# The residual of an attention block added to the output projection by float32 transposes

## The edit

The eight products of the halves become four transposes of the unsplit float32 `xTf`, which accumulate on the projection. Since `xTf` has to live until the projection of its item, it gets two buffers by the item's parity, and `qkf` becomes a tile of its own. ScalarE's write of `xTf` waits for the projection that last read this buffer (`s_wo`); VectorE's split no longer waits for it. The float32r identity goes.

```diff
-        ident_r = sb("ident_r", [P, P], F32R)
...
-        xTf = sb("xTf", [P, NC, S])
+        xTf = sb("xTf", [P, 2, NC, S])
...
-        qkf = xTf
+        qkf = sb("qkf", [P, 2, S])
...
                             for c in range(NC):
-                                for a in (0, 1):
-                                    last = mm(M0[:, t, c * P:(c + 1) * P], xT[:, 1 - par, a, c, t * P:(t + 1) * P],
-                                              ident_r[:], start=False, stop=(c == NC - 1 and a == 1))
+                                last = mm(M0[:, t, c * P:(c + 1) * P], xTf[:, 1 - par, c, t * P:(t + 1) * P],
+                                          ident[:], start=False, stop=(c == NC - 1), is_transpose=True)
...
                 for c in range(NC):
-                    if not (isinstance(i, int) and i == 0) and c == 0:
-                        act.wait_ge(s_qhl, i * 2)
-                    act.activation(xTf[:, c], M1[:, c], ident_f, bias=cur[:, par, 2 + c:3 + c],
+                    if not (isinstance(i, int) and i < 2) and c == 0:
+                        act.wait_ge(s_wo, i - 1)
+                    act.activation(xTf[:, par, c], M1[:, c], ident_f, bias=cur[:, par, 2 + c:3 + c],
                                    scale=cur[:, par, c:c + 1]).then_inc(s_xTf, 1)
 
             def qk_evac(i, c, M):
                 act.wait_ge(s_qk, i * 2 + c + 1)
-                if c > 0:
+                if c > 0 or not (isinstance(i, int) and i == 0):
                     act.wait_ge(s_qhl, i * 2 + c)
-                else:
-                    act.wait_ge(s_xhl, i + 1)
...
-                dve.tensor_copy(xT[:, par, 0], xTf[:]).then_inc(s_xhi, 1)
+                dve.tensor_copy(xT[:, par, 0], xTf[:, par]).then_inc(s_xhi, 1)
                 dve.wait_ge(s_xhi, i + 1)
-                dve.tensor_tensor(xT[:, par, 1], xTf[:], xT[:, par, 0].bitcast(F32), ALU.subtract).then_inc(s_xhl, 1)
+                dve.tensor_tensor(xT[:, par, 1], xTf[:, par], xT[:, par, 0].bitcast(F32), ALU.subtract).then_inc(s_xhl, 1)
...
-                link(dve.tensor_copy(ident_b[:], ident[:]))
-                dve.tensor_copy(ident_r[:], ident[:]).then_inc(s_split, 1)
+                dve.tensor_copy(ident_b[:], ident[:]).then_inc(s_split, 1)
...
                     if nxt and h == AT_DVE["x split"]:
-                        if post:
-                            dve.wait_ge(s_wo, i)
                         x_split(i + 1, 1 - par)
```

## What the kernel has to compute

```python
x = _ln(src) * (1.0 + scale) + shift
q, k, v = heads(x @ Wq + bq), heads(x @ Wk + bk), heads(x @ Wv + bv)
scores = q @ k.T / sqrt(16) + attention_bias
scores = where(src_mask, -inf, scores)
ctx = softmax(scores) @ v
x = x + (ctx @ Wo + bo)          # here
h = _ln(x) * g2 + beta2
x = x + gelu2(h @ W1 + b1) @ W2 + b2
# then a stencil over (token, channel) with two grids, scaled by dt, and a maximum with 0
```

## The kernel as it stood

| | before |
|---|---|
| median of 3 runs | 1478.05 us (1477.92 to 1479.91) |
| the profiled execution, its own time | 1478.45 us |
| span of the profiled execution | 1476.7 us |
| mean granted TensorE clock | 0.981 |
| TensorE matmul busy | 1370.7 us (93%) |
| TensorE weight load busy (overlaps matmul) | 1196.9 us (81%) |
| ScalarE busy | 1075.4 us (73%) |
| VectorE busy | 1028.5 us (70%) |
| GpSimd busy | 877.1 us (59%) |

### Profiler output for the unedited kernel

The page is one execution under the profiler, slowest core; times in us unless marked ns, Lnnn a source line. Parts: engine busy times, 40 slices in busy tenths (PEclk is TensorE's granted clock), DMA queues, the critical chain, the costliest instruction groups (busy, mean ns, idle before and its releaser), DMA issues. The chain is left out here.

```text
span 1476.7 us, 41031 instructions
## 1 busy us (share of the span) xinstructions
PE 1370.7 (93%) x11824; PEld 1196.9 (81%) x11824; DVE 1028.5 (70%) x3787; ACT 1075.4 (73%) x3236; POOL 877.1 (59%) x1002
## 2 busy tenths in 40 slices
PE   3779999999999999999999999999999999999973
PEld 3558888888888888888888888888888888888863
DVE  5667677777777776777777777777777777777642
ACT  1557777777787777778777777877877787787741
POOL 2005666666566666656666665666666566666566
PEclk9789999999999999999999999999999999999997
DMA  8355554456555455556545555644555565455500
GB/s 245 108 151 137 158 151 134 132 157 152 156 158 148 133 133 158 155 152 163 146 133 139 152 159 145 170 142 131 142 149 160 143 172 140 136 142 144 152 8 14
DMA packets 231015, 210.46 MB, mean 143 GB/s; under 512 B 29536, under 2 KB 230400, under 8 KB 230912
## 3 DMA queue, kind: packets, MB, share of 16 engines
q1 hardware_dynamic: 230912, 209.47, 51.4%
HBM read 150.68 MB, written 8.39 MB: 108 GB/s over the span
## 5 line engine op out<-in xcount | busy, mean ns | idle before, releaser
L749 ACT ACTIVATE Pb<-bias,nmax 128x256 f32<-128x256 f32 x1024 | 511.2, 504 | 176.1 <-DVE nmax L969 153.7
L969 DVE CUSTOM_DVE_ANT_0 bias<-pS,bias 128x256 f32<-128x256 f32 x1024 | 388.9, 419 | 113.2 <-PE pS L511 84.3
L521 PE MATMUL pT<-ident,Pb 128*128 128x128 f32 x2048 | 311.2, 275 | 6.8 <-DVE PT L850 3.2
L510 PE MATMUL pS<-Ks,Qs 128*128 128x256 f32 x1024 | 303.2, 355 | 13.8 <-DMA Ks<-qk 10.4
L511 PE MATMUL pS<-mneg,ident_b 128*128 128x256 bf16 x1024 | 273.1, 285 | 0.0
L510 PEld LDWEIGHTS pS<-Ks,Qs 128*128 128x128 f32 x1024 | 201.2, 196 | 68.1 <-issue 29.1
L521 PEld LDWEIGHTS pT<-ident,Pb 128*128 128x128 f32 x2048 | 238.9, 141 | 13.8 <-ACT PT L724 5.2
L478 PE MATMUL M<-hT,w_hl 128*128 128x256 f32 x1536 | 212.6, 288 | 3.2 <-DVE hT L1028 2.0
L478 PE MATMUL M<-w_hl,g_hl 128*128 128x256 f32 x1536 | 206.2, 287 | 4.6 <-POOL g_hl L430 4.6
L724 ACT ACTIVATE PT<-pT 128x512 f32<-128x512 f32 x352 | 205.1, 583 | 0.0
L749 ACT ACTIVATION_READ_ACCUMULATOR Pb<-bias,nmax 128x1 f32 x1024 | 197.8, 193 | 0.0
(11 more groups left out here) (137 smaller groups left out, 2343.4 us busy)
## 6 DMA issues: line engine op xcount, KB each, us to landing
bias<-fside SPq DMA_DIRECT2D x256, 512.0 KB, 4.7
Qs<-qk SPq DMA_DIRECT2D x384, 64.0 KB, 2.7
Ks<-qk SPq DMA_DIRECT2D x384, 64.0 KB, 2.6
src<-x SPq DMA_DIRECT2D x32, 256.0 KB, 4.9
out<-u SPq DMA_DIRECT2D x32, 256.0 KB, 4.9
mask_w<-mask SPq DMA_DIRECT2D x32, 64.0 KB, 4.4
PT<-W SPq DMA_DIRECT2D x1, 1024.0 KB, 10.0
grids<-B_grid SPq DMA_DIRECT2D x3, 256.0 KB, 6.0
```

The lines of the kernel that those rows point to most:

```text
L510: mm(pS[n % 2][:, t, :], Qs[:, hd // 2, t * P:(t + 1) * P], Ks[:, hd, :], start=True, stop=False)
L521: last = nc.tensor.transpose(pT[n % 2][:, k, t * P:(t + 1) * P], Pb[:, n % P_RING, t, k * P:(k + 1) * P], ident[:])
L749: act.activation(Pb[:, n % P_RING, t], bias[:, n // GROUP % 2, n % GROUP, t], ACT.Exp, scale=-1.0, bias=nmax[:, n, t:t + 1], accum_out=sum ...
L969: dve.tensor_tensor_reduce(out=bias[:, n // GROUP % 2, n % GROUP, t], in0=pS[n % 2][:, t], in1=bias[:, n // GROUP % 2, n % GROUP, t], scal ...
```

## Timing with the edit

The edit saved 0.97% of the run time.

| | before | after |
|---|---|---|
| median, us | 1478.43 (1477.92 to 1479.91, 4 runs) | 1464.60 (1463.37 to 1465.57, 4 runs) |
| ratio | | 0.9903, 95% interval 0.989 to 0.9915 |
| the profiled execution, its own time, us | 1478.45 | 1465.57 |
| span of the profiled execution, us | 1476.7 | 1463.8 |

The kernel became faster by 13.8 us, about 0.9%. The direction was forecast; the size was not: 24 us were expected, and 1464.6 us lies just above the range of 1449 to 1464 us.

The account below looks back on a forecast made before the run. The prediction took TensorE to bound the kernel: 0.81 us saved per item, 25.9 us over 32 items, less about 2 us for a bubble and waits, gave 1478 - 24 = 1454 us, with 1449 to 1464 us in 8 cases of 10.

Parts of the forecast that it names:

- TensorE's order sets the time: Whole kernel: TensorE's matmuls busy 1370.7 of 1476.7 us, so the whole saving lies in its own order, which sets the end.
- nothing came back as a new wait: Behind the projection: scores, VectorE's minimum and second norm begin earlier by the same amount, so little returns as a new wait.
- The accumulating transposes issue as one record per call: At the projection: if they issued as two records per call instead, eight remain and the time stays near 1478 us.
- ScalarE's write of the next item's transposed input: Its moved wait for the projection is already over; in the slower case it holds ScalarE some 0.3 us per item, 1488 us.
- the sum's price of the two kinds: Residual at the projection: eight products 1.16 us, four transposes 0.35 us; 0.81 us back per item, 25.9 us for 32.
- The 2 us that the prediction took off for a bubble: At the projection: about 2 us off the gain for float32 products and transposes alternating twice per item and waits on ScalarE.

## Looking back

### Why the prediction was right in direction and wrong in size

The main cause of the measured gain is that four instructions of 128 columns per item leave TensorE's order; that the remaining four are of another kind adds nothing. A 128-column product with the identity takes 0.11 us there, and a float32 transpose takes the same; four fewer per item shorten the item by 0.44 us, from 42.97 to 42.53 us, and 0.44 x 31 = 13.6 us, for the 31 periods between 32 projections, is nearly all of the measured 13.8 us. The kernel with the old products, but only those of the high halves, four instead of eight, took 1465.2 us, the time of the changed kernel (1464.6 us); the changed kernel with its four transposes issued twice took 1478.5 us, the time of the kernel before (1478.4 us). The block from the first pass of the projection to the mask product behind the residual took 1.85 us with the residual left out, 2.30 us with four instructions of either kind, and 2.73 or 2.74 us with eight.

What held. TensorE's order sets the time here: the item shortens by what leaves this order at the projection, and nothing came back as a new wait. TensorE does wait elsewhere in the item, for ScalarE's normalised input, but 29.8 us in 31 waits before and after alike. The accumulating transposes issue as one record per call and not as two like the plain float32 product. ScalarE's write of the next item's transposed input, which now waits for the projection, loses nothing by it: ScalarE stood there for 0.3 us, once. In the kernel with the transposes issued twice it stood there 6.7 us in all, and the time was still that of eight products.

What failed is the sum's price of the two kinds. The prediction let eight products cost 1.16 us, as two runs of 0.58 us from the start of the first product to the start of the next record, and four transposes 0.35 us in the same way, so that an item gave back 0.81 us. Measured against the block without a residual, eight products cost 2.74 - 1.85 = 0.89 us and four transposes 2.30 - 1.85 = 0.45 us. Both readings went wrong at the border of a run, in opposite directions, and so both errors raised the gain. The views of the two lines show it (shortest, median and longest record in ns), first the products before, then the transposes after:

```profile
L635 PE MATMUL M<-ident_r,xT x256: 272/275/412, 96.4 to 1425.2; 128*128 128x128 f32 x128
```

```profile
L633 PE MATMUL M<-ident,xTf x128: 272/273/273, 97.8 to 1411.8; 128*128 128x128 f32 x128
```

The median product is 275 ns long, but the longest 412 ns: the first product of a run behind a float32 pass has a record that begins about 0.14 us early, before the pass has run its time. (The mean of all of them, 309 ns, is three of 275 and one of 412.) The passes in front seem cheaper by a little more, four in 0.68 instead of 0.87 us; the other 0.05 us returns where the next pass begins early in its turn, so that four passes last 1.08 instead of 1.03 us. That the 0.14 us is not work of the products follows from the block: with it eight of them would cost 8 x 0.11 + 2 x 0.14 = 1.16 us, the prediction's sum, and they cost 0.89 us. So 0.58 us from start to start was 0.14 us of the pass in front and four products of 0.11 us. At the end of the transposes it is the other way: the float32r product behind them begins its record 0.08 us early, so that 0.35 us was 0.43 us less 0.08. The trace of the kernel before held the other reading too: four transposes of the probabilities take from 741.83 to 742.27 us, 0.44 us, where the projection's float32 pass stands behind them. With the two corrections the sum of the prediction gives 2 x 0.44 - 0.43 = 0.45 us per item, where 0.44 us was measured.

The 2 us that the prediction took off for a bubble where float32 passes and transposes alternate were not there either: with all four transposes in one run behind the projection, one change of kind per item in place of two, the kernel took 1465.6 us and the block 2.29 us, in place of 1464.6 and 2.30 us. That this deduction brought the forecast nearer to the measured time was luck.

The Trainium skill, on the page TensorE: Matmul & The Clock Gate, in the section on PE-mode transpose, gives about 275 ns for a 128x128 bf16 transpose within a kernel, most of it access latency. The float32 transposes here have records of 273 ns, close to that figure for another type. That length is not the price in TensorE's order: four such records start within 0.43 us, 0.11 us each, as the doubling of the transposes shows.

### What to carry to other kernels

To price an instruction on a pipelined engine, do not take the time from the first start of a run to the first start of the next kind: compare the record lengths at the border with the usual one, take off what is longer, or use the spacing inside a run, and measure a block between two records of equal kind and length. Where an engine's order sets the time and an instruction of 128 columns costs the same in either kind, count instructions: a change of kind alone buys nothing, half as many buys half their price. Before building on such a sum, doubling one part of the kernel gives its price directly.

### What the runs showed of the hardware that was not expected

A float32 transpose that accumulates on a running sum and a float32r product of the same 128x128 size cost the same on TensorE, 0.11 us each, although their weight loads are recorded with different lengths (141 ns for the transposes, 190 to 192 ns for the products). The float32 passes of the projection, 256 columns each, take 0.22 us (1.73 us for eight), twice as much. This points to the columns as what sets the price, and not to the weight load that each of these instructions has; but no run varied the width or left out the weight loads, so it is not shown. Going over from one kind to the other cost nothing that the block of 2.30 us shows. The start of a record is not the start of an instruction's turn: at the borders of kinds records began up to 0.19 us early.
